# Mixture-of-experts block on one core: down product turned round, with split weights and split activations

**Profile.** The page is one execution under the profiler, slowest core; times in us unless marked ns, Lnnn a source line. Parts: engine busy times, 40 slices in busy tenths (PEclk is TensorE's granted clock), DMA queues, the critical chain, the costliest instruction groups (busy, mean ns, idle before and its releaser), DMA issues. The chain is left out here.

```text
span 180.9 us, 6187 instructions
## 1 busy us (share of the span) xinstructions
PE 166.1 (92%) x2616; PEld 133.5 (74%) x2616; DVE 139.6 (77%) x311; ACT 84.9 (47%) x178; POOL 91.1 (50%) x77
## 2 busy tenths in 40 slices
PE   7878999759979999799999999999998799999992
PEld 7865577538756788587778878787867688788992
DVE  1549687747789897959888888989995769998541
ACT  3089976495594804774654135723111533223110
POOL 0226324774149599533714459718806455304880
PEclk9999999996999999999999999999999999999999
DMA  5895000000000570000000930000049200029601
GB/s 159 273 416 189 4 9 5 4 0 4 4 0 5 201 269 4 2 0 5 0 4 18 321 139 2 4 2 0 4 95 332 102 0 0 4 59 276 248 2 58
DMA packets 5595, 14.56 MB, mean 80 GB/s; under 512 B 1088, under 2 KB 1472, under 8 KB 5568
## 3 DMA queue, kind: packets, MB, share of 16 engines
q1 hardware_dynamic: 5136, 13.71, 22.5%
q10 hardware_dynamic: 432, 0.47, 1.3%
HBM read 13.06 MB, written 1.11 MB: 78 GB/s over the span
## 5 line engine op out<-in xcount | busy, mean ns | idle before, releaser
L360 POOL TENSOR_TENSOR hg<-h,gates 128x512 f32<-128x512 f32 x32 | 41.1, 1291 | 34.4 <-DVE h L864 20.0
L502 ACT ACTIVATE th<-A 128x512 f32<-128x512 f32 x32 | 19.2, 599 | 47.6 <-PE A L1296 47.5
L326 POOL TENSOR_TENSOR m_exp<-rest_in,m_all 128x512 fp32r<-128x512 f32 x16 | 16.8, 1049 | 34.9 <-DVE m_all L741 34.5
L1341 PEld LDWEIGHTS Y<-W,hg 128*128 128x128 f32 x256 | 31.7, 191 | 3.4 <-issue 1.3
L1341 PE MATMUL Y<-W,hg 128*128 128x128 f32 x256 | 33.4, 278 | 0.5 <-POOL hg L360 0.5
L852 DVE SCALAR_TENSOR_TENSOR sl<-th,A 128x512 f32<-128x512 f32 x32 | 21.7, 679 | 7.1 <-ACT th L502 7.0
L864 DVE SCALAR_TENSOR_TENSOR h<-A,sl 128x512 f32<-128x512 f32 x32 | 21.8, 681 | 2.6 <-PE A L1296 2.3
L731 DVE TRANSPOSE_TENSOR_REDUCE m_part<-SC 128x32 f32<-128x1024 f32 x14 | 17.4, 1243 | 6.1 <-PE SC L1214 6.1
L493 ACT ACTIVATE P<-SC 128x512 f32<-128x512 f32 x28 | 15.6, 606 | 10.7 <-PE SC L1225 10.7
L1214 PE MATMUL SC<-q_blk,kT 32*32 32x128 f32 x896 | 16.3, 272 | 2.9 <-ACT P L493 1.7
L1214 PEld LDWEIGHTS SC<-q_blk,kT 32*32 32x32 f32 x896 | 12.5, 103 | 6.8 <-issue 3.7
(11 more groups left out here) (125 smaller groups left out, 313.6 us busy)
## 6 DMA issues: line engine op xcount, KB each, us to landing
gates<-gate_rows SPq DMA_DIRECT2D x16, 512.0 KB, 5.7
W<-in_w SPq DMA_DIRECT2D x3, 576.0 KB, 8.6
xc<-in_x SPq DMA_DIRECT2D x4, 256.0 KB, 8.4
out_y<-x SPq DMA_DIRECT2D x4, 256.0 KB, 6.6
ctxT<-in_ctx_t SPq DMA_DIRECT2D x3, 256.0 KB, 9.4
rest_in<-in_rest_w SPq DMA_DIRECT2D x1, 454.0 KB, 7.1
ctxT<-in_ctx_t ACTq DMA_DIRECT2D x1, 256.0 KB, 4.8
first_in<-in_first_w ACTq DMA_DIRECT2D x1, 133.0 KB, 3.4
```

The lines of the kernel that those rows point to most:

```text
L326: pool.tensor_tensor(m_exp[u % 2][:].rearrange("p (k c) -> p k c", c=QUAD), eye.unsqueeze(1).to_broadcast([D, 16, QUAD]), m_all[u % 2][:, ...
L360: pool.tensor_tensor(hg[j % GATED][:], h[at % ACTS][:], gates[n % 2][:, e - 1, :], ALU.mult)\
L502: act.activation(th[at % 2][:], up_bank(n, e, 0), ACT.Tanh, scale=0.5).then_inc(th_ready, 1)
L1341: last = pe.matmul(Y0[:, t * D:(t + 1) * D], hidden[:, t * D:(t + 1) * D], W2[:, e, :], start=(e == SHARED and t == 0), stop=(e == EXPERTS ...
```

**Starting point.**

- time, median of 2 runs: 182.87 us (182.6 to 183.14)
- the profiled execution: time, span: 182.7 us, 180.9 us
- mean granted TensorE clock: 0.99
- busy: PE, PEld, DVE, ACT, POOL: 166.1, 133.5, 139.6, 84.9, 91.1 us

**Task.**

```python
x = x + tanh(g_xattn) * attn(layernorm(x), ctx)            # 32 batches of 64 tokens, 64 keys
n = layernorm(x)
scores = softmax(n @ router_w); sel = top_k(scores + expert_bias, 2)
def swiglu(n, w1, w2, w3): return silu(n @ w1) * (n @ w3) @ w2
x = x + tanh(g_ffn) * (swiglu(n, sw1, sw2, sw3) + sum(scores[e] * swiglu(n, w1[e], w2[e], w3[e]) for e in sel))
```

**Patch.** The weights `W2` are scaled by tanh(g_ffn) and split into a high (fp32r) and a low part, in three thirds, by ScalarE and GpSimd. For each expert ScalarE rounds the activations to a high part `hh`, and GpSimd or VectorE makes the low part `hl`. `down` is three products of 512 columns with the weights stationary, so that `Y0` holds the result turned (features by tokens). The residual comes into `Y0` by identity products with `x2` stationary. `finish` is a copy on ScalarE, and the turned result is stored. The key sums on GpSimd go, and the denominators of all chunks go over both key halves on TensorE. `xn` shares the memory of `x2`, and the raw weights that of `gates[1]`; there are two buffers of `hg` in place of three. Scores of chunk 1's second window go to the bank `A13` too. The order of steps on every engine is new, the early steps among them.

```diff
-GATED = 3
+GATED = 2
...
+        gates = [sb(f"gates{n}", [D, EXPERTS, CHUNK]) for n in range(2)]
+        W1, W2, W3 = (gates[1][:].rearrange("p e c -> p (e c)")[:, k * ALL_E * D:(k + 1) * ALL_E * D].rearrange(
+            "p (e n) -> p e n", e=ALL_E) for k in range(3))
...
-        xn = [sb(f"xn{n}", [D, PAIRS, D]) for n in range(2)]
+        xn = x2
...
+        hh = [sb(f"hh{n}", [D, CHUNK], F32R) for n in range(2)]
+        hl = [sb(f"hl{n}", [D, CHUNK], F32R) for n in range(2)]
...
-            return A13 if n == 0 and w % 2 else SC
+            return A13 if 4 * n + w in (1, 3, 5) else SC
...
+        def low_on_pool(n, e):
+
+            return e % 2 == 0 and e != EXPERTS if n > 1 else e != EXPERTS
...
-                pool.tensor_tensor(P_sum[at % 2][:], p[:, :, 0], p[:, :, 1], ALU.add).then_inc(psum_ready, 1)
...
-                old = j - GATED
-                if old >= 0:
-                    pool.wait_ge(y_mm, ALL_E * (old // EXPERTS) + old % EXPERTS + 2)
+                if j >= GATED:
+                    m, k = (j - GATED) // EXPERTS, (j - GATED) % EXPERTS + 1
+                    if low_on_pool(m, k):
+                        pool.wait_ge(low_by_pool, lows_before(m, k, True) + 1)
+                    else:
+                        pool.wait_ge(low_by_dve, lows_before(m, k, False) + 1)
...
+            def low_pool(n, e):
+
+                at = ALL_E * n + e
+                pool.wait_ge(hh_ready, at + 1)
+                if at > 1:
+                    pool.wait_ge(y_mm, at - 1)
+                pool.tensor_tensor(hl[at % 2][:], sent(n, e)[:], hh[at % 2][:].bitcast(F32), ALU.subtract)\
+                    .then_inc(low_by_pool, 1)
...
+            def split_high2(k):
+                act.wait_ge(down_in, 16)
+                act.wait_ge(tg_ready, 1)
+                act.activation(W2[:, third(k)], W2[:, third(k)], ACT.Copy, scale=tg[:, 1:2]).then_inc(down_scaled, 1)
+                act.wait_ge(down_scaled, k + 1)
+                act.activation(W2h[:, third(k)], W2[:, third(k)], ACT.Copy).then_inc(split_hi2, 1)
+
+            def high(n, e):
+
+                at = ALL_E * n + e
+                if e == SHARED:
+                    act.wait_ge(h_ready, at + 1)
+                else:
+                    act.wait_ge(hg_ready, routed(n, e) + 1)
+                if at > 1:
+                    act.wait_ge(y_mm, at - 1)
+                act.activation(hh[at % 2][:], sent(n, e)[:], ACT.Copy).then_inc(hh_ready, 1)
+
+            def finish(n):
+
+                act.wait_ge(y_mm, ALL_E * (n + 1))
+                act.activation(x2[n][:].rearrange("p t d -> p (t d)"), Y0[:], ACT.Copy).then_inc(finished, 1)
...
-                dve.scalar_tensor_tensor(out=x2[n][:], in0=Y0[:].rearrange("p (t d) -> p t d", t=PAIRS),
-                                         scalar=tg[:, 1:2], in1=x2[n][:], op0=ALU.mult, op1=ALU.add)\
-                    .then_inc(finished, 1)
...
-                if n == 0:
-                    for kh in range(2):
-                        for j in range(COLT):
-                            last = pe.matmul(to[j * QUAD:(j + 1) * QUAD, D:2 * D], den, p[:, kh, 2 * j:2 * j + 2, :],
-                                             start=(kh == 0), stop=(kh == 1), skip_group_check=True)
-                else:
-                    if t % 2 == 0:
-                        pe.wait_ge(psum_ready, half - 1)
+                for kh in range(2):
                     for j in range(COLT):
-                        last = pe.matmul(to[j * QUAD:(j + 1) * QUAD, D:2 * D], den,
-                                         P_sum[half % 2][:, t % 2, 2 * j:2 * j + 2, :], start=True, stop=True,
-                                         skip_group_check=True)
+                        last = pe.matmul(to[j * QUAD:(j + 1) * QUAD, D:2 * D], den, p[:, kh, 2 * j:2 * j + 2, :],
+                                         start=(kh == 0), stop=(kh == 1), skip_group_check=True)
...
+                if n == 0 and e % 3 == 0:
+                    pe.wait_ge(split_lo2, e // 3 + 1)
+                pe.wait_ge(hh_ready, at + 1)
                 if e == SHARED:
-                    pe.wait_ge(h_ready, at + 1)
-                    hidden = h[at % ACTS]
+                    pe.wait_ge(x2_ready, PAIRS * (n + 1))
+                    for t in range(PAIRS):
+                        pe.matmul(Y0[:, t * D:(t + 1) * D], x2[n][:, t, :], ident, start=(t == 0), stop=False,
+                                  skip_group_check=True)
+                pe.matmul(Y0[:], W2h[:, e, :], hh[at % 2][:], start=False, stop=False, skip_group_check=True)
+                pe.matmul(Y0[:], W2l[:, e, :], hh[at % 2][:], start=False, stop=False, skip_group_check=True)
+                if low_on_pool(n, e):
+                    pe.wait_ge(low_by_pool, lows_before(n, e, True) + 1)
                 else:
-                    pe.wait_ge(hg_ready, routed(n, e) + 1)
-                    hidden = hg[routed(n, e) % GATED]
-                for t in range(PAIRS):
-                    last = pe.matmul(Y0[:, t * D:(t + 1) * D], hidden[:, t * D:(t + 1) * D], W2[:, e, :],
-                                     start=(e == SHARED and t == 0), stop=(e == EXPERTS), skip_group_check=True)
-                last.then_inc(y_mm, 1)
+                    pe.wait_ge(low_by_dve, lows_before(n, e, False) + 1)
+                pe.matmul(Y0[:], W2h[:, e, :], hl[at % 2][:], start=False, stop=(e == EXPERTS),
+                          skip_group_check=True)\
+                    .then_inc(y_mm, 1)
```

More of the change, by code:

```diff
@@ L163, in routed, with sent, lows_before @@
             return EXPERTS * n + e - 1
+        def sent(n, e):
+            return h[(ALL_E * n + e) % ACTS] if e == SHARED else hg[routed(n, e) % GATED]
+        def low_on_pool(n, e):
+            return e % 2 == 0 and e != EXPERTS if n > 1 else e != EXPERTS
+        def lows_before(n, e, on_pool):
+            return sum(low_on_pool(m, k) == on_pool for m in range(n + 1) for k in range(e if m == n else ALL_E))
         def third(k):
@@ L269, in gates_to_all @@
                 sp.wait_ge(gate_out[n], 16)
+                if n == 1 and k == 0:
+                    sp.wait_ge(split_lo[0], 3)
+                    sp.wait_ge(split_lo2, 3)
+                    sp.wait_ge(split_lo[1], 3)
                 if n > 1:
@@ L618, in _ @@
             split_high1(2)
+            tanh_half(0, 1)
             keys_out(2, 0)
+            values_out(2, 0)
+            high(0, 0)
             tanh_half(0, 2)
-            values_out(2, 0)
             values_out(2, 1)
-            keys_out(2, 1)
-            split_high3(2)
-            tanh_half(0, 3)
+            x_norm(3)
             probs(2, 0, 0)
             probs(2, 0, 1)
+            high(0, 1)
+            tanh_half(0, 3)
+            keys_out(2, 1)
+            split_high2(2)
@@ L628, in _ @@
+            x2_norm(1)
             tanh_half(0, 4)
+            x2T_out(1)
+            tanh_half(0, 5)
             probs(2, 1, 0)
+            high(0, 2)
             probs(2, 1, 1)
-            tanh_half(0, 5)
-            x2_norm(1)
             tanh_half(0, 6)
-            x2T_out(1)
-            x_norm(3)
+            xT_out(3, None)
+            high(0, 3)
+            spread_q(3, 0, None)
+            tanh_half(0, 7)
+            spread_q(3, 1, None)
+            router_exp(1)
             probs(2, 2, 0)
-            tanh_half(0, 7)
@@ L638, in _ @@
-            router_exp(1)
             probs(2, 2, 1)
-            xT_out(3, None)
-            spread_q(3, 0, None)
+            high(0, 4)
             tanh_half(0, 8)
-            spread_q(3, 1, None)
             spread_q(3, 2, None)
+            spread_q(3, 3, None)
+            high(0, 5)
+            tanh_half(1, 0)
             probs(2, 3, 0)
+            high(0, 6)
             probs(2, 3, 1)
-            spread_q(3, 3, None)
-            tanh_half(1, 0)
             keys_out(3, 0)
+            tanh_half(1, 1)
@@ L650, in _ @@
+            high(0, 7)
+            tanh_half(1, 2)
             values_out(3, 0)
-            tanh_half(1, 1)
-            tanh_half(1, 2)
             probs(3, 0, 0)
-            keys_out(3, 1)
+            tanh_half(1, 3)
             probs(3, 0, 1)
-            tanh_half(1, 3)
+            high(0, 8)
+            values_out(3, 1)
+            high(1, 0)
+            tanh_half(1, 4)
             probs(3, 1, 0)
             probs(3, 1, 1)
-            tanh_half(1, 4)
             tanh_half(1, 5)
-            values_out(3, 1)
+            keys_out(3, 1)
@@ L662, in _ @@
+            high(1, 1)
+            finish(0)
+            x2_norm(2)
             tanh_half(1, 6)
-            x2_norm(2)
+            probs(3, 2, 0)
+            probs(3, 2, 1)
+            x2T_out(2)
             tanh_half(1, 7)
-            x2T_out(2)
-            probs(3, 2, 0)
+            high(1, 2)
+            router_exp(2)
+            high(1, 3)
             tanh_half(1, 8)
-            probs(3, 2, 1)
-            router_exp(2)
-            tanh_half(2, 0)
```

(297 more changed lines are left out.)

338 lines of the change are left out of this document (177 added, 161 removed).

**Estimate beforehand.** TensorE was taken as the bound, busy 166.1 of 180.9 us; its net -1.1 us, a nearly level tail, 0 to 4 us from the new order and a slower side of 189 us led to 181.0 us, 8 in 10 between 175.5 and 187.5.

**After the run.** Run time went up by 4.3%.

The changed kernel takes 190.81 us (median of 11 runs, 189.42 to 193.39) where the kernel before takes 182.58 us (10 runs). The ratio is 1.043, 95% interval 1.040 to 1.047: slower by 4.3%, against a forecast of 181.0 us. Some executions fall into a slower state: the ratios and intervals of this document go by the others alone and so differ a little from quotients of the medians, and the profiles of the changed kernel (193.39 us, 2.6 us above its median), of the kernel without low parts and of the one with bare work were taken in the slower state.

What follows compares the result with a forecast made beforehand.

Steps and rivals of the forecast that it cites:

- TensorE bounds the kernel: Whole kernel before the change: TensorE, busy 166.1 of 180.9 us with no gap from 80 to 120 us, sets the time.
- the listed waits for single ones: TensorE's waits in the profile before: single stops, none above 1.3 us, most of them before 60 us.
- The sum for TensorE, -1.1 us: TensorE's net work: down products -6.8 us, identity products +3.6 us, denominators +2.1 us.
- 2.1 was forecast: Denominators of chunks 1 to 3 over both key halves on TensorE instead of key sums on GpSimd: 2.1 us more.
- 6.8 - 3.6 = 3.2: Output bank on TensorE: 36 down products give back 6.8 us, identity products for four chunks cost 3.6 us.
- The three terms of the new product: Each new down product: three fp32r products of 512 columns, 0.23 + 0.24 + 0.24 us, put at 0.70 against 0.89 us.
- GpSimd about 114 us: GpSimd's busy time: loses 14.4 us of key sums, gains 34 + 3 us for 25 low parts and weights, from 91.
- ScalarE about 27 us more: ScalarE's busy time over the whole kernel: a gain of about 27 us.
- VectorE "a few": VectorE's busy time over the whole kernel: a gain of a few us, not itemised.
- None becomes the fullest.: GpSimd, ScalarE and VectorE: with their added work, none of them becomes the fullest engine.
- The tail, "nearly level" at 3.4 us: After the last up product: hidden, weighting, high, low and last product take 3.4 us, against 3.58 us before.
- The slower side: Down products wait on three in-order queues with two buffers; half of 36 stopping TensorE 0.4 us gives 189 us; slower: 0.23.

**Why the prediction was wrong.**

**The main cause.** The changed kernel is 4.3% slower because of the work of the 36 subtractions that make the low parts of the activations on VectorE and GpSimd. With these left out and every product of TensorE kept, the kernel took 182.65 us, as fast as before; with them as bare work that waits for no other engine it took 189.66 us. Twelve subtractions stand in its own list (11.4 us). The 24 on GpSimd hold VectorE up where it runs an operation with two inputs in SBUF: with GpSimd's 24 alone VectorE was busy 138.9 us, without any low part 131.6 us. In the changed kernel VectorE was then the fullest engine, 19.6 of 20 us from 120 to 140 us (17.9 before the change), and from 90 to 162 us what TensorE waited for was in the main VectorE: 4.2 us for its old steps `sl`, `h` and the residual. The place of this load seems to count for more than its sum: the key sums that the change took from GpSimd had held VectorE up too (139.6 us with them, 133.1 without, in the kernel before), and cost no time there.

**TensorE bounds the kernel, so its work is summed first.** True of the kernel before, but it did not hold for the changed one. Taking 6.5 us of work from TensorE in the changed kernel gave only 1.6 us. The profile before had two warnings. From 80 to 100 us VectorE was busy 17.3 of 20 us beside TensorE's 20.0. And TensorE's longest wait in sum was for VectorE's `sl`, three stops behind 60 us, where the prediction took the listed waits for single ones:

```profile
PE A L1294 <- DVE sl L852: 2.4, 3, 1.2
```

**The sum for TensorE, -1.1 us.** It came out as +2.6 us in the profile. The denominators cost 3.0 us where 2.1 was forecast, and the work on the output bank fell from 39.2 to 38.1 us, a gain of 1.1 where 6.8 - 3.6 = 3.2 was forecast. (The three terms of the new product add up to 0.71 us and not 0.70, which makes 6.5 of the 6.8; the identity products took 4.4 us and not 3.6; and a product that starts after a wait takes longer, 0.50 us where one in a row takes 0.40.) These errors are small beside the loss, and the denominators, put into the kernel before alone, cost nothing (182.35 us).

**GpSimd about 114 us, ScalarE about 27 us more, VectorE "a few"; "None becomes the fullest."** This is the step that failed: VectorE became the fullest. GpSimd (113.1, with 24 low parts and not 25) and ScalarE (110.0 against 84.9) came out near the forecast. But the new order gave VectorE twelve low parts, ten of them in the last two chunks, which the "few" did not price; they were 11.4 us. Nor did the prediction charge GpSimd's new work to VectorE (7.3 us), although the profile before shows the blocking: an operation of 32 columns (`score`) took 1.30 us at 152.8 us there, and 0.18 us in the kernel without low parts. The comparison was also made over the whole span (VectorE 77% before and after), which hides a stage at 98%.

**The tail, "nearly level" at 3.4 us.** The prediction added up weighting, rounding, subtraction and the last product as the new tail. From the end of the last up product (182.8 us) to the last product's end (188.45 us) it took 5.7 us. In the estimate every step followed at once. In the trace `h` begins 1.0 us after the up product, since `sl` comes first, and the weighting takes 1.66 us beside a VectorE low part instead of 1.29. From the end of the last product with the weights `W1`, the last but one up product, to the end of the span it is 9.5 us in the changed kernel (182.1 to 191.6), 8.4 before (172.5 to 180.9) and 8.3 without low parts (173.3 to 181.6): the tail is about 1.2 us of the loss, and it too goes with the low parts.

**The slower side: each down product waits for weighting, rounding and subtraction on three queues, 189 us.** The time is near by luck; the mechanism is not the one that the runs show. The estimate had 18 stops of 0.4 us. The profile has four stops of TensorE at the down products, 3.5 us in all, and one of 1.9 us without low parts, where the waits for weighting and rounding stay and the time is that of the kernel before. With the low parts made, but TensorE's third product not reading them and not waiting for them, the kernel took 191.47 us: nothing came back.

**What stays open.** GpSimd's 24 low parts alone make about 6.1 us, and leaving out VectorE's twelve gives back about 2.4 us, either to within about 2 us; VectorE's twelve alone were not run. Of the 6.1 us, 1.8 are seen to go through VectorE: at the ninth `h` two operations of 256 columns took 1.30 and 1.38 us instead of 0.41 and 0.42, and TensorE waited for the residual behind them. How much of the rest is VectorE's blocking and how much is GpSimd's other work coming later (weighting, maxima, the root for the norm) was not separated. Whether the waits of the two queues add anything to the work lies inside the intervals (ratio 1.037 without them, 1.043 with them). A better placing of the low parts was not tried.

**What to carry to other kernels.**

Before work is moved to GpSimd, count how much of VectorE's list has both inputs in SBUF in that stage, and charge part of the GpSimd time to VectorE there as well (here 7.3 us for 31.5 us of low parts); credit what leaves GpSimd in the same way (6.5 us for 14.4 us of key sums). Operations that read one input from PSUM kept their 0.67 to 0.69 us. Compare engines stage by stage: an engine at 77% of the span can be at 98% where it matters, and when the fullest engine has a neighbour at nearly 90%, price what the change adds to the neighbour first. When a change has many parts, leave out the one that adds work off the bound: here that run settled the cause, while taking 6.5 us of work from TensorE moved the time by 1.6 us.

**What the runs showed of the hardware.**

The size of the blocking was not expected: a VectorE operation of 32 columns stretched from 0.18 to 1.27 us, and in the mean of four the difference to the row maximum (`lg`) from 0.57 us without low parts to 0.84 us with them. It goes the other way too: the last weighting on GpSimd took 1.66 us beside a VectorE low part, against 1.29.

TensorE also stood still three times in the early stage with no wait that the profile shows:

```profile
PE AV L1365 <- issue: 1.9, 1, 1.9
PE M L1307 <- issue: 1.3, 1, 1.3
PE AV L1361 <- issue: 1.2, 1, 1.2
```

These are 4.4 us. The profile before has no such stop; the kernel without low parts has one, of 1.6 us, and is as fast as before. They can account for little of the loss: all three stand before the first `h`, which begins 0.9 us later than without low parts, where the whole span is 10.0 us longer. What they are was not found.
